# Delta stage: stages with a lag of their own in heads, a new order, and one ring of four PSUM banks

### Which function is being tuned?

```python
mixed = jax.nn.silu(_causal_conv1d(hidden_states @ w_qkv, conv_w))   # q, k, v; 4 taps
z = hidden_states @ w_z; b = hidden_states @ w_b; a = hidden_states @ w_a
q, k = _l2norm(q), _l2norm(k); beta = _sigmoid(b)
g = -jnp.exp(A_log) * jax.nn.softplus(a + dt_bias)
def step(St, inp):
    q_t, k_t, v_t, g_t, b_t = inp
    St = St * jnp.exp(g_t)[..., None, None]
    v_old = jnp.einsum('bhk,bhkv->bhv', k_t, St)
    delta = (v_t - v_old) * b_t[..., None]
    St = St + k_t[..., None] * delta[:, :, None, :]
    return (St, jnp.einsum('bhk,bhkv->bhv', q_t, St))
core = core * jax.lax.rsqrt(var + EPS) * norm_weight * jax.nn.silu(z)
return core.reshape(Bb, Ss, VDIM) @ w_out
```

### What was edited?

- `WINDOW` becomes `ORDER`: the same names in a new order, without `cm0` to `cm3` and with `loadw` and `loadwo` (before, SP's `head`). The number of plus signs behind a name is its lag in heads: in window w the stage works for head w - lag. There are 19 windows; a stage is left out of a window where its head isn't in 0 to 15. Lag 0: row0, row1, gap0, gap1, gap2, yz, conv1, conv0, conv_r1, conv_r0, tapa1. Lag 3: core_r3, project3, project_r3. The other turns have lag 2, and so have gate1, gate_r1, am0 to am3, scatx, scaty, loadw and loadwo; the rest has lag 1.
- `loadw` stands behind scaty and ahead of scatx, and waits for the last conv, vals or gate fill of its head.
- The order at the edge of a window is for PE `... core2 conv1 conv0 vals2 project2 vals3 core3 | gate1 conv3 project3 v0 conv2 y0`, for DVE `lane12 tapc7 vals_r2 tapa1 project_r2 vals_r3 | scal tapb1 tapc1 tapa0 tapb0 tapc0 tapa3 tapb3 m0 project_r3 tapc3 a0 tapa2 xa0`, for POOL `corev3 gap0 gap1 gap2 yz | gap3 am0 am1 ds0 am2 nscal ds1`, for SP `row0 gathr puty loadwo row1 putx | scaty loadw scatx row2 row3 gath`. On DVE `mt2 mt3 nl0 nl1 nl2 xb1 st1 nl3 at2 at3 o1 rhs2` follow one another.
- `pKQ` is gone, `pp` has four banks, and the grams are fills like the others. The idle products of the last head are gone.
- `cm` and its constant are gone; `nl` multiplies by `nck`.
- Waits are rewritten for the lags: silu of the first v tile waits for the vals of the head before, gate_r for oz where it waited for corev, scal for ds, qs and st.

```diff
-NPP = 2
-BANK_USERS = ("conv", "queries", "keys", "vals", "gate", "core", "project")
+NPP = 4
+BANK_USERS = ("conv", "gram", "queries", "keys", "vals", "gate", "core", "project")
...
+def window(w):
+
+    return [(w - LAG[name], name) for name in WINDOW if 0 <= w - LAG[name] < HK]
...
+        WINDOWS = range(HK + max(LAG.values()))
+        USE = {}
+        for w in WINDOWS:
+            for what in window(w):
+                if stem(what[1]) in BANK_USERS:
+                    USE[what] = len(USE)
...
         def run(eng, stages):
...
+            for w in WINDOWS:
+                for h, name in window(w):
                     f = stages.get(stem(name))
                     if f:
+                        at = At(h, name)
                         digits = name[len(stem(name)):]
                         f(at, int(digits)) if digits else f(at)
...
+            def loadw(at):
+
+                if at.H + 2 < HK:
+                    sp.wait_ge(s_full, 1 + max(use(at.H, n) for n in WINDOW if stem(n) in ("conv", "vals", "gate")))
+                    load_w(w_head_dram[at.H + 2:at.H + 3], at.s)
...
             def nl_(at, c):
-                p = c % 2
                 dve.wait_ge(s_mt, CH * at.PH + c + 1)
-                dve.wait_ge(s_cm[p], 2 * at.PH + c // 2 + 1)
-                dve.tensor_tensor(nl[:, units(c)], nl[:, units(c)], cm[p][:], ALU.mult).then_inc(s_nl[p], 1)
+                dve.wait_ge(s_scal, at.PH + 1)
+                dve.tensor_tensor(nl[:, units(c)], nl[:, units(c)], over(nck[at.ps][:, units(c)], 2, P),
+                                  ALU.mult).then_inc(s_nl[c % 2], 1)
...
             def gram(at, c):
                 s = at.ps
-                wait(pe, s_at, CH * at.PH + c - 1)
+                ps = fill(at, f"gram{c}")
...
             def v(at, lh):
...
-                if at.kind == "last":
-                    pe.wait_ge(s_at, CH * HK)
-                    idle_products(k, pe, flat(pKQ[0]), 2, 256)
```

More of the change, by code:

```diff
@@ L56 @@
 C_SIGN = C_IOTA + MAXE
[L57 to L58 removed]
+C_TOKEN = C_SIGN + P
 C_SPARE = C_TOKEN + NT
@@ L331, in _ @@
             dve.tensor_tensor(sc[:, :, BETAV, :], sc[:, :, BETA, :], emlo[:], ALU.mult).then_inc(beta_ready, 1)
[L334 to L343, removed]
@@ L344 @@
-dl3 output3 oz2 lane6 lane7 gate_r0 lane8 corev2 lane9 core2 project_r1 o3 oz3 lane10 gate2 lane11 core_r2 square3
-lane12 at2 gate_r2 project2 factor3 corev3 gate1 yl tapc7 putx puty project_r2 vals2 gate_r1 silu7 at3 core3
-vals_r2 vals3 am1 vals_r3 core_r3 project3 scaty am2 project_r3 scatx am3
+ORDER = """
+scal+ gate1++ core_r3+++ tapb1+ gap3+ conv3+ silu1+ tapc1+ project3+++ scaty++ tapa0+ conv_r3+ v0++ tapb0+ am0++
+gate_r1++ tapc0+ conv2+ silu0+ tapa3+ y0++ tapb3+ am1++ dexp0+ queries0+ m0++ conv_r2+ v1++ loadw++ project_r3+++
@@ new lines @@
+tapc3+ qsq0+ v2++ ds0++ a0++ conv5+ dexp1+ tapa2+ y2++ m2++ xa0++ am2++ y1++ tapb2+ silu3+ m1++ v4++ scatx++ a2++
+tapc2+ nscal+ keys0+ xb0++ silu2+ queries1+ a1++ conv_r5+ gram0+ tapa5+ ds1++ m4++ xa1++ y4++ tapb5+ v3++ keys_r0+
+row2+ mt0+ oz0++ gram1+ ksq0+ tapc5+ solve0++ at0+ a4++ mt1+ keys1+ factor0++ qsq1+ at1+ conv4+ dl0++ st0++ update0++
+row3+ tapa4+ keys_r1+ corev0++ output0++ o0++ ksq1+ tapb4+ y3++ rhs1++ conv_r4+ recall1++ ds2++ tapc4+ gram2+ m3++
+mt2+ recallq1++ dexp2+ mt3+ gath+ factor1++ nl0+ v5++ a3++ nl1+ gram3+ dexp3+ nl2+ solve1++ oz1++ xb1++ qs1++ conv6+
@@ L347 @@
+project1++ lane8+ gap0 output3++ dl3++ lane9+ row1 lane10+ gate2+ square3++ o3++ core2++ core_r2++ gap1 lane11+ conv1
+project_r1++ gate_r2+ conv0 lane12+ yl+ gap2 tapc7+ vals2+ silu7+ vals_r2+ putx+ project2++ tapa1 conv_r1 vals3+ yz
+project_r2++ conv_r0 core3++ vals_r3+
 """.split()
+WINDOW = [name.rstrip("+") for name in ORDER]
+LAG = {name.rstrip("+"): name.count("+") for name in ORDER}
 CONVS = [(t, b) for t in range(NTILE) for b in range(B)]
 TURN_STAGES = ("v", "m", "y", "a", "xa", "xb", "recall", "recallq", "rhs", "qs", "solve", "dl", "ds", "output", "o",
-               "update", "st", "square", "factor", "oz", "corev", "core", "core_r", "project", "project_r")
@@ L534, in wait, with taken @@
                 eng.wait_ge(s, v)
[L536 to L545, removed]
+        def taken(eng, h, names):
+            last = {}
+            for n in names:
+                b, uses = on_bank(h, n)
+                last[b] = max(uses, last.get(b, 0))
+            for b, uses in last.items():
                 eng.wait_ge(s_free[b], uses + 1)
[L548 to L550 removed]
         def filled(eng, at, name):
[L554 to L555 removed]
+            eng.wait_ge(s_full, use(at.h, name) + 1)
+            b, _ = on_bank(at.h, name)
             return pp[b], s_free[b]
```

153 lines of the change are left out of this document (57 added, 96 removed).

### Where does the old version spend its time?

One profiled execution on the slowest core, in us unless ns is written; L12 is line 12 of the kernel. 1 busy time (PEld: TensorE's weight loads), 2 busy tenths in 40 slices (PEclk: granted clock), 3 DMA queues, 4 the chain that ended last, 5 costly groups with the idle time before them and its releaser, 6 DMA issues. The chain is left out here.

```text
span 1679.8 us, 30971 instructions
## 1 busy us (share of the span) xinstructions
PE 1500.5 (89%) x10304; PEld 1057.7 (63%) x10304; DVE 1203.7 (72%) x2693; ACT 877.3 (52%) x2495; POOL 894.5 (53%) x1101
## 2 busy tenths in 40 slices
PE   3679999999999999899999999999899899997897
PEld 3347676676766767667676676767555455555675
DVE  4679788888888988889889897895454355435345
ACT  1547657577585775857758667573311123341121
POOL 0647586686776767767668686683400112122232
PEclk9789999999999999999999999999899978779999
DMA  1120201202112021120220202100021450000413
GB/s 43 70 68 7 63 16 54 68 8 62 18 54 67 8 63 42 33 65 8 62 56 20 63 14 56 40 18 12 1 86 34 160 206 1 1 1 20 139 54 110
DMA packets 128652, 82.73 MB, mean 49 GB/s; under 512 B 92304, under 2 KB 110992, under 8 KB 128368
## 3 DMA queue, kind: packets, MB, share of 16 engines
q1 hardware_dynamic: 125152, 73.52, 15.6%
q0 software_dynamic: 2256, 6.18, 1.0%
q10 hardware_dynamic: 1088, 1.05, 0.2%
HBM read 62.97 MB, written 17.74 MB: 48 GB/s over the span
## 5 line engine op out<-in xcount | busy, mean ns | idle before, releaser
L943 DVE SCALAR_TENSOR_TENSOR dr_acc<-dr_raw,dr_wh,dr_acc 128x512 f32<-128x512 f32 x384 | 353.4, 934 | 46.0 <-ACT dr_acc L808 42.0
L1160 PE MATMUL dr_pp<-xnT,dr_wh 128*128 128x512 f32 x512 | 244.1, 611 | 5.9 <-DMA dr_wh<-in_w_head 5.3
L1160 PEld LDWEIGHTS dr_pp<-xnT,dr_wh 128*128 128x128 f32 x512 | 92.9, 194 | 89.4 <-issue 71.6
L733 POOL TENSOR_TENSOR dr_dT<-dr_rows,dr_hs 128x512 f32<-128x512 f32 x64 | 75.5, 1179 | 136.4 <-issue 121.3
L1192 PE MATMUL dr_pp<-dr_wh,xnT 128*128 128x256 f32 x512 | 124.5, 387 | 12.7 <-DVE x L1140 6.6
L1323 PE MATMUL dr_pp<-dr_wo,xn 128*128 128x256 f32 x512 | 124.6, 387 | 3.6 <-issue 1.8
L807 ACT ACTIVATE dr_raw<-dr_pp 128x512 f32<-128x512 f32 x128 | 76.2, 595 | 93.0 <-PE dr_pp L1160 67.9
L772 POOL TENSOR_TENSOR xn<-xn,dr_zs 128x512 f32<-128x512 f32 x64 | 95.7, 1495 | 43.4 <-DVE xn L1135 32.4
L1192 PEld LDWEIGHTS dr_pp<-dr_wh,xnT 128*128 128x128 f32 x512 | 95.7, 192 | 29.8 <-DVE x L1140 10.1
L1993 POOL TENSOR_SCALAR_AFFINE_SELECT at_pT<-at_pT 128x128 f32<-128x128 f32 x128 | 36.1, 292 | 141.2 <-ACT at_pT L2140 140.1
L760 POOL TENSOR_TENSOR dr_ds<-dr_dl,dr_hs 128x512 f32<-128x512 f32 x48 | 57.0, 1187 | 99.8 <-ACT dr_dl L909 99.8
(11 more groups left out here) (297 smaller groups left out, 3835.6 us busy)
## 6 DMA issues: line engine op xcount, KB each, us to landing
dr_rows<-gt_rows SPq DMA_DIRECT2D x64, 256.0 KB, 3.5
dr_wh<-in_w_head SPq DMA_DIRECT2D x16, 776.0 KB, 4.5
ex_w<-in_moe SPq DMA_DIRECT2D x18, 608.0 KB, 11.4
dr_wo<-in_w_out SPq DMA_DIRECT2D x16, 256.0 KB, 4.7
dr_sorted_x<-ex_zero SPq DMA_DIRECT2D x1, 3999.0 KB, 29.2
so_xt<-dr_sorted_x SPq DMA_DIRECT2D x3, 1032.0 KB, 10.7
m_w<-in_moe SPq DMA_DIRECT2D x8, 384.0 KB, 3.1
dr_blocks_l<-dr_nl SPq DMA_DIRECT2D x128, 16.0 KB, 1.7
```

Source lines behind the costliest of these rows:

```text
L943: dve.scalar_tensor_tensor(acc[q][:], raw[q][:, w:w + S], wh[at.ps][:, col:col + 1], acc[q][:], ALU.mult, ALU.add).then_inc(done[q], 1)
L1160: mm = pe.matmul(flat(ps), wh[at.ps][:, w0:w0 + P], k.xnT[:, kt, b * S:(b + 1) * S], start=(kt == 0), stop=(kt == KT - 1))
```

### How fast was the old version?

| what | us |
| --- | --- |
| median of 3 runs | 1684.51 |
| lowest and highest of them | 1678.29, 1691.55 |
| the profiled execution, its time | 1681.62 |
| its span, first to last instruction | 1679.8 |
| PE busy | 1500.5 (89%) |
| DVE busy | 1203.7 (72%) |
| POOL busy | 894.5 (53%) |
| ACT busy | 877.3 (52%) |
| mean granted clock of PE, share of full | 0.953 |

### Faster or slower?

The kernel now needs 4.2% less time.

The changed kernel takes 1613.2 us (median of three runs, 1611.23 to 1616.57) where the one before takes 1684.5: a ratio of 0.958, 95% interval 0.951 to 0.964. The forecast was 1631 with a range of 1590 to 1695. Its direction and the size of a window came out; of the some 17 us that it lacked, about half lie in the windows (8.7) and half in the first head (8.1), which it had at nothing.

The account below looks back on a forecast made before the run. Waits of engines with fixed stage orders, no engine being full, bound a 69.1 us window; 6.2 - 0.8 - 1.8 = 3.6 us saved in each of fifteen. Sum: 1681.6 - 54 + 3 = 1630.6 us, range 1590 to 1695.

Parts of the forecast that it names:

- (1): Window edge: DVE's waits for conv_r1 and project3 cost nothing, 3.6 us saved per window; cross-check lane12-to-m0 12.8 to 9.1.
- (2): POOL's cm products removed: nl's wait for them goes, 1.0 us saved per window; nl stays at 0.73 us on DVE.
- (3): DVE ahead of xb0: tapa2 earlier and gaps earlier remove the wait for ACT's a2, 1.6 us per window.
- (4): New delays in a window: X's scatters behind the load cost 0 to 4.0 us, 0.8 taken; POOL and ring cost none.
- POOL's train: Gaps, yz and am products ahead of ds0 on POOL: end by 24.4 us after yl, cost 0, 2.5 us in hand.
- rival D: POOL's products ahead of ds0 run late through row2 and SP, slower than before: 1708 us, chance 0.18.
- The ring: Four common PSUM banks instead of 2 + 2: gate3 waits for at2, cost 0 to 0.7 us, none taken.
- (5): PE near its estimated 61 us per window: 1.8 us kept for its merge-chain waits, giving a 65.5 us window.
- (6): Last head without idle products: -5 us for their absence, up to +9 in sum for a lower clock; +3 taken.
- (7): First head keeps its work, windows 0 and 1 together being the old prologue: 0, within 3 us.
- A: Rival 'packed': the waits are gone and nothing comes instead, 1592 us, chance 0.15.
- C: Rival 'the interference stays': shorter edge, other steps delayed, 0 to 1.5 us per window left; say 1673 us, chance 0.22.

Follow-up runs that it names:

- e2: Changed kernel with only the window's edge put back (conv1, conv0 and tapa1 open, project3 and project_r3 close their head's window): 1697.5 us.
- e1: Kernel before with cm removed, nl multiplying by nck: 1668.6 us, ratio 0.990 to the kernel before.
- e3: Changed kernel with cm back on POOL, cm0 and cm1 behind nscal, cm2 behind ds1, cm3 behind oz0: 1681.9 us.
- e12: Changed kernel with cm back on POOL, and in addition xb1 moved ahead of nl0 on DVE: 1637.3 us.
- e6: Changed kernel with the head weights' load (loadw) behind X's scatters, as before: 1609.1 us.
- e4: Changed kernel with the banks split as before, two for the grams and a ring of two for all other fills: 1742.7 us.
- e5: Changed kernel with nine calls of two idle products put back into the last head: 1622.5 us.
- e7: Changed kernel with nl2 and nl3 on POOL behind ds1 instead of on DVE: 1592.3 us.
- e10: Changed kernel with nl2 and nl3 on POOL, and m0 moved one tap earlier on DVE, ahead of tapb3: 1589.8 us.
- e9: Changed program with its ring of four, but the order and lags of before without cm, at2 and at3 moved behind nl3: 1702.3 us.

### Why was the prediction right or wrong?

(1) *The edge.* The two waits went, as said, and in e2 both come back, with 84 us. Wrong was the cross-check that had m0 at 9.1 us after lane12. It came at 13.3. Its error is in the main the term "nine taps at 0.76", 6.8 us: that price was read where POOL was idle, and the change itself put POOL's gaps beside four of these taps, which take 1.52 each. The nine took 10.3 (0.73, 1.10 and 8.44). The sum also had no term for DVE's wait for vals among them, 1.3 in that timeline. The edge's path did not get shorter. As I read it, the gain came another way: DVE does taps there that it had to do somewhere, in time in which it had waited.

(2) *cm.* Right for the order in which its wait was measured (e1: 15 us). In the new order it hangs on the path to `xb1` and X, and taking it away is worth 69 (e3), or 24 with `xb1` out of the way (e12). nl did not stay at 0.73; it takes 0.89 in the mean.

(3) *tapa2 ahead of xa0.* The wait ahead of X's transposes fell from 1.62 to 0.2 per window, as said; that this part did it is not shown, as no run takes it alone.

(4) *What can come instead.* X behind the load: landing rose from 1.9 to 4.7, within the bounds, and cost nothing that e6 can tell; in four windows y0 waits for m0, not for X. The 0.8 was not paid. POOL's train: its ds wait for ACT's dl (34.8 us in four windows), and PE waits 0.2 us for a ds; rival D did not happen. The ring: "cost 0 to 0.7, I take none" priced four pooled banks rightly (PE waits for no bank in the four windows), and missed that they are what the rest needs: 129 us hang on them (e4).

(5) *PE closes in.* The term "I keep 1.8 us for that" was mis-sized: that wait of PE (L1246 before) fell to nothing, and PE's largest is 1.4 for m0. What took the place of the 1.8 and the 0.8 was 1.5 us of slower DVE work. The window was forecast at 65.5 and measured 65.4, partly by luck, as errors cancel: DVE's idle time fell by 5.4 of the forecast 6.2, and the 3.9 that a later window gained is near the forecast 3.6 with other terms. The other 5 to 6 of the 8.7 us that the windows gave over the forecast come from the first three, which the rows of five later windows could not show. Why those were long before was not tried.

(6) *The last head.* Forecast +3, bounds -5 and +9, and -3.6 for the fifteenth edge. From `scal` of head 15 to v0 of the last turn it takes 69.5 us before and after, so that edge gave nothing. The turn went from 56.4 to 53.6, -2.8 where +3 was forecast. The clock did fall without the idle products, and it cost some: the same instructions took 3.1 us less in e6 at 0.93. The idle products cost as much as they gave back (e5). So both terms of this step exist, and their difference was put 5.8 us too high. The rule of the Trainium skill named there is borne out in its direction (0.87 against 1.00) and not in the price that I worked out from it.

(7) *The first head.* "0, within 3 us" failed: -8.1. The stretch from 40 us to `scal` of head 1 took 66.5 before, and 58.3 in the changed kernel; with the same first head 62.8 in e5, 61.3 in e6 (e7 and e10, with nl2 and nl3 on POOL: 63.7 and 64.0). The five average 62.0. But the order of before took less than 66.5 in other runs too, 64.6 in e1 and 64.9 in e9. The three runs with the order of before average 65.3, so some 3 us are the kernel's as far as so few executions show, and the rest of the 8.1 is luck of the profiled pair. The busy time and clock of that stretch, before, after and e10:

```profile
40.00:106.45 66.45, 40.93 (x123) 24.49 (x122) 45.89 (x70) 32.97 (x76) 35.03 (x42) 0.79 0.17 53
```

```profile
40.00:98.34 58.34, 38.37 (x115) 23.65 (x116) 39.92 (x68) 33.08 (x75) 24.51 (x34) 0.86 0.21 67
```

```profile
40.00:103.99 63.99, 44.57 (x123) 27.04 (x122) 40.09 (x68) 34.40 (x79) 27.50 (x36) 0.77 0.20 61
```

The granted clock differs as well, 0.77 to 0.86 for nearly the same work. Why the kernel's part exists was not tried.

Of the rivals, A's 1592 needed all waits gone at no price; DVE kept 3.9 us of idle time in a window. C did not happen: its sign was a window over 68. The signs of being wrong stayed away as well: the last head's turn took 53.6 us at a clock of 0.87, where over 65 at under 0.8 would have counted.

### What carries over to other kernels?

A wait measured in the old order prices its removal in that order only. The same cm was worth 15 us in one order and 69 in the other; undoing any one of the three parts here (edge 84, cm 69, ring 129) costs about as much as the whole change brings (71) or more, so such parts are priced together, or by what stands behind each in the new queues. When a wait on an in-order engine is long, look first for a stage in front of it that reads nothing of the late result: moving six transposes gave back 45 us. And take an instruction's time from a stretch in which the other engines do what they will do after the change.

### What did the runs show of the hardware that was not expected?

Two elementwise engines slow each other. A tap of DVE takes 0.75 us with POOL idle and 1.52 in the mean beside POOL's gap products; the first of the two products of a gap takes 1.48 us beside the taps and 1.04 where DVE mostly has products out of PSUM (L701, timeline of after):

```profile
622.63 1.48 POOL L701 TENSOR_TENSOR dr_dT<-dr_rows,dr_hs 128x512 f32<-128x512 f32 x1 [1.95 <-DVE dr_hs L902]
...
631.57 1.04 POOL L701 TENSOR_TENSOR dr_dT<-dr_rows,dr_hs 128x512 f32<-128x512 f32 x1 [2.65 <-issue]
```

nl, 727 ns before, is 1506 in e3 beside POOL's cm. The Trainium skill, "SBUF — State Buffer", section "Who interferes with whom", says that a DVE instruction with two SBUF inputs contends with a GpSimd instruction that reads SBUF. The rows agree: tap and nl both have two such inputs. A product of DVE with one input in PSUM, vtok, takes 679 to 688 ns in the means over four windows of before, after, e3, e4 and e9.

Four small scatters issued behind a load of 776 KB land in 4.7 us in the median where they land in 1.9 to 2.0 without it ahead of them.

Idle products raised the granted clock and still gained nothing. The last turn took 53.6 us at a granted clock of 0.87 without them and 53.7 at 1.00 with nine calls of them; the same instructions without them took 50.5 at 0.93 in another execution.
